# Layer-norm statistics of x moved between three stages of a fused attention and feed-forward kernel

### What is the reference?

```python
def _layernorm(x, axis=-1, eps=1e-05):
    m = jnp.mean(x, axis=axis, keepdims=True)
    v = jnp.var(x, axis=axis, keepdims=True)
    return (x - m) / jnp.sqrt(v + eps)

x = x + _L0_xattn_ref(ctx_768, _layernorm(x, axis=-1), mask_BxS2_bk0, ...)   # latent attention; it norms its latents again
x = x + _L0_ffn_ref(_layernorm(x, axis=-1), L0_ffn_clip_x, ...)              # quantised feed-forward
x = x + _L1_xattn_ref(_layernorm(x, axis=-1), ctx_768, ...)                  # attention to the context
x = x + _L1_ffn_ref(_layernorm(x, axis=-1), L1_ffn_Wg, ...)                  # routed feed-forward, 8 experts
```

### Which lines change?

The setup takes the statistics of batch 0 alone, and has a semaphore of its own for that batch's load. The latent stage takes those of batch 1 in its prologue, after the first `split_ln`, and those of batches 2 and 3 in step 14 of units 3 and 7; GpSimd takes their roots between its other work. The same step of units 11 and 15 takes the statistics of the finished batches 0 and 1 for the feed-forward stage, with the root on GpSimd at the end of the stage. The feed-forward stage takes those of batches 2 and 3 alone.

```diff
--- before.py
+++ after.py
@@ -199,7 +199,8 @@
 
     s_w = k.sem("s_w")
     s_small = k.sem("s_small")
-    s_x = k.sem("s_x")
+    s_x = k.sem("s_x0")
+    k.s_x = k.sem("s_x")
     s_ident = k.sem("s_ident")
     s_turned = k.sem("s_turned")
     s_hi = k.sem("s_hi")
@@ -219,7 +220,7 @@
             sp.dma_start(k.CT[0:C, :, :], a["ctx_768"].rearrange("b c n -> c b n")).then_inc(s_w, 16)
             xv = a["x"].rearrange("b (t p) n -> p (b t) n", p=P)
             for b in range(B):
-                sp.dma_start(k.X[:, b * TB:(b + 1) * TB, :], xv[:, b * TB:(b + 1) * TB, :]).then_inc(s_x, 16)
+                sp.dma_start(k.X[:, b * TB:(b + 1) * TB, :], xv[:, b * TB:(b + 1) * TB, :]).then_inc(k.s_x if b else s_x, 16)
             for i, name in enumerate(("L0_xattn_ln_l_g", "L0_xattn_ln_l_b")):
                 sp.dma_start(k.lng[:, i, :], a[name].rearrange("(c p) -> p c", p=P),
                               allow_slow_non_contiguous=True).then_inc(s_small, 16)
@@ -250,15 +251,8 @@
 
             pool.wait_ge(s_var, 1)
             inverse_root(pool, link, k.crstd[0:C, :], k.cvar[0:C, :], k.mhalf[0:C, 0:B])
-            mh = k.mhalf[:, 0:TB]
-            for b in range(B):
-                pool.wait_ge(s_var, b + 2)
-                rstd, var, tmp = (x[:, b * TB:(b + 1) * TB] for x in (k.rstd, k.var, k.bntmp))
-                inverse_root(pool, link, rstd, var, mh)
-                link(pool.tensor_tensor(var, var, rstd, ALU.mult))
-                link(pool.tensor_tensor(var, var, rstd, ALU.mult))
-                inverse_root(pool, link, tmp, var, mh)
-                link(pool.tensor_tensor(rstd, rstd, tmp, ALU.mult))
+            pool.wait_ge(s_var, 2)
+            x_roots(k, pool, link, 0)
 
         @block.scalar
         def _(act):
@@ -290,9 +284,8 @@
                 dve.tensor_tensor(dst["lo"][0:m, i, at:at + n], k.bank[j % NB][0:m, 0:n],
                                   f32(dst["hi"][0:m, i, at:at + n]), ALU.subtract).then_inc(s_lo, 1)
 
-            dve.wait_ge(s_x, B * 16)
-            for b in range(B):
-                x_stats(k, dve, link, s_var, b)
+            dve.wait_ge(s_x, 16)
+            x_stats(k, dve, link, s_var, 0)
             dve.wait_ge(s_small, 13 * 16)
             link(dve.tensor_scalar(k.gam[:, 0:1], k.gam[:, 0:1], float(E0) ** -0.5, None, ALU.mult))
             for dst, src in ((k.mask[:], mb[:]), (k.maskT[0:C, :], mbT[0:C, :])):
@@ -333,7 +326,7 @@
     OS = {x: sb(f"OS_{x}", [P, 2, KD, P], F32R) for x in ("hi", "lo")}
 
     names = ("z zt lnf ls pj pv qk vk ssr rn qn tc th tl cc cm cs cd mn rt rk rd sc ex av ou ot on o2 oh ol yo xa bo "
-             "dve init").split()
+             "dve init pool stat rs").split()
     s = {n: k.sem(f"a_{n}") for n in names}
     NQ = S // CH
     NS = NQ * NK
@@ -396,6 +389,7 @@
 
         @block.gpsimd
         def _(pool):
+            link = Link(pool, s["pool"])
             pool.memset(f32(KA[:, :, C:KOFF]), 0.0).then_inc(s["init"], 1)
             pool.wait_ge(s["init"], 1)
             pool.memset(f32(KB[E0:E0 + 1, :, :]), 1.0).then_inc(s["init"], 1)
@@ -416,10 +410,22 @@
                     pool.tensor_tensor(xt, xt, k.bo0[:].unsqueeze(1).broadcast_to([P, 2, D]), ALU.add)\
                         .then_inc(s["bo"], 1)
 
+            def first_roots(b):
+                pool.wait_ge(s["stat"], b)
+                x_roots(k, pool, link, b)
+                pool.sem_inc(s["rs"], 1)
+
+            first_roots(1)
             for b in range(B):
                 for j in range(NK):
                     inverse_norm(b * NK + j)
                 add_bias(b)
+                if b and b + 1 < B:
+                    first_roots(b + 1)
+            for b in range(B - 2):
+                pool.wait_ge(s["stat"], B + b)
+                sl = slice(b * TB, (b + 1) * TB)
+                inverse_root(pool, link, k.rstd[:, sl], k.var[:, sl], k.mhalf[:, 0:TB])
 
         @block.vector
         def _(dve):
@@ -428,6 +434,8 @@
             def z(pr):
                 if pr >= 1:
                     dve.wait_ge(s["zt"], pr)
+                if pr >= NP:
+                    dve.wait_ge(s["rs"], pr // NP)
                 for n in tiles_of(pr):
                     b, j = divmod(n, NK)
                     t = b * TB + j
@@ -533,6 +541,9 @@
                 if p + 1 < NP:
                     z(p + 1)
                 split_ln(p)
+                if p == 0:
+                    dve.wait_ge(k.s_x, (B - 1) * 16)
+                    x_stats(k, dve, link, s["stat"], 1)
                 for n in tiles_of(p - 1) if p else []:
                     mean_squares(n)
                 for n in tiles_of(p - 2) if p >= 2 else []:
@@ -561,6 +572,8 @@
                         norm_out(2 * u - 1)
                     if st == 13:
                         norm_out(2 * u)
+                    if st == 14 and u % H0 == H0 - 1:
+                        x_stats(k, dve, link, s["stat"], (2, 3, 0, 1)[u // H0])
                     if v < NU:
                         if st in (6, 8):
                             context_max(v, st // 2 - 3)
@@ -1101,7 +1114,8 @@
             link(pool.memset(wgq[:, :, FF0:], 0.0))
             link(pool.memset(wuq[:, :, FF0:], 0.0))
             pool.memset(wdq[:, nj, :], 0.0).then_inc(s["padded"], 1)
-            for b in range(B):
+            pool.sem_inc(s["rstd"], 2)
+            for b in range(2, B):
                 x_rstd(k, pool, link, s["stat"], s["rstd"], b)
             pool.wait_ge(s["diag"], 2)
             for j in range(J0):
@@ -1127,10 +1141,12 @@
                 dve.scalar_tensor_tensor(nmr[:, sl], k.mean[:, sl], -1.0, k.rstd[:, sl], ALU.mult, ALU.mult)\
                     .then_inc(s["nmr"], 1)
 
-            for b in range(B):
+            dve.sem_inc(s["stat"], 2)
+            for b in range(2):
+                offsets(b)
+            for b in range(2, B):
                 x_stats(k, dve, link, s["stat"], b)
-                if b:
-                    offsets(b - 1)
+            offsets(2)
             link(dve.memset(wm[:], 1.0))
 
             dve.wait_ge(s["w"], 5 * 16)
@@ -2258,6 +2274,17 @@
 
 
 
+def x_roots(k, pool, link, b):
+
+    mh = k.mhalf[:, 0:TB]
+    rstd, var, tmp = (x[:, b * TB:(b + 1) * TB] for x in (k.rstd, k.var, k.bntmp))
+    inverse_root(pool, link, rstd, var, mh)
+    link(pool.tensor_tensor(var, var, rstd, ALU.mult))
+    link(pool.tensor_tensor(var, var, rstd, ALU.mult))
+    inverse_root(pool, link, tmp, var, mh)
+    link(pool.tensor_tensor(rstd, rstd, tmp, ALU.mult))
+
+
 def program(nc, a, out):
     with ExitStack() as ctx:
         k = Core(nc, ctx)
```

### What did one profiled run look like?

How to read it: one execution, slowest core, us unless ns; L and a number is a source line. 1 busy time by engine, 2 the same in 40 slices (tenths; PEclk the granted TensorE clock), 3 DMA queues, 4 the chain that set the end, 5 groups by cost and what they waited for, 6 DMA issues and landing times.

```text
span 2788.9 us, 32340 instructions
## 1 busy us (share of the span) xinstructions
PE 2524.2 (91%) x12000; PEld 1880.0 (67%) x12004; DVE 1495.7 (54%) x2857; ACT 1319.0 (47%) x2177; POOL 274.3 (10%) x214
## 2 busy tenths in 40 slices
PE   3699999999856558887999999999999999999999
PEld 2355555555433446664788888888888888888887
DVE  5554545544388666664665555444444444444444
ACT  2355545555368224343656444444444444444444
POOL 4110110100032134431000000000000000000000
PEclk9699999999978669998999999999999999999999
DMA  2000000000000000001000000000000000000000
GB/s 87 0 1 1 1 1 1 1 1 1 13 19 1 18 2 1 2 1 37 33 12 12 12 12 12 12 12 16 12 12 12 12 12 12 12 12 5 8 23 31
DMA packets 48289, 33.95 MB, mean 12 GB/s; under 512 B 22736, under 2 KB 43652, under 8 KB 48004
## 3 DMA queue, kind: packets, MB, share of 16 engines
q1 hardware_dynamic: 48132, 31.87, 4.0%
HBM read 27.26 MB, written 4.19 MB: 11 GB/s over the span
## 4 chain that ended last, share of the span: by engine, by line
PE 52%; DVE 0%; POOL 0%; ACT 0%; issue 0%; DVEq 0%; POOLq 0%; ACTq 0%
PE psum L2213 26%; PE psum L2226 17%; PE psum L2228 9%; PE psum L2190 0%; PE psum L1019 0%; DVE X L2061 0%; PE psum L2198 0%; DVE X L2067 0%; DVE bnraw L110 0%; POOL rstd L126 0%; DVE zT_lo L1998 0%; DVE ZE L1009 0%; ACT zT_hi L2125 0%; POOL rstd L125 0%; ACT GT L2131 0%
## 5 line engine op out<-in xcount | busy, mean ns | idle before, releaser
L2226 PE MATMUL psum<-WS,hS_hi 128*128 128x512 f32 x2048 | 748.3, 399 | 0.2 <-DVE X L2067 0.2
L2037 DVE TENSOR_TENSOR hS_lo<-hF,hS_hi 128x512 fp32r<-128x512 f32 x512 | 348.4, 689 | 658.3 <-ACT hS_hi L2155 655.6
L2152 ACT ACTIVATE hF<-psum,b 128x512 f32<-128x512 f32 x512 | 353.1, 690 | 724.2 <-PE psum L2213 724.1
L2213 PE MATMUL psum<-zT_hi,WS 128*128 128x512 f32 x2048 | 643.7, 395 | 2.5 <-DVE zT_lo L1998 2.5
L2228 PE MATMUL psum<-WS,hS_lo 128*128 128x256 f32 x2048 | 573.0, 280 | 0.0
L2226 PEld LDWEIGHTS psum<-WS,hS_hi 128*128 128x128 f32 x2048 | 384.3, 188 | 100.0 <-DVE X L2067 10.4
L2228 PEld LDWEIGHTS psum<-WS,hS_lo 128*128 128x128 f32 x2048 | 386.1, 189 | 21.5
L2213 PEld LDWEIGHTS psum<-zT_hi,WS 128*128 128x128 f32 x2048 | 349.4, 188 | 70.2 <-issue 2.9
L2155 ACT ACTIVATE hS_hi<-psum,b 128x512 fp32r<-128x512 f32 x512 | 349.1, 682 | 0.0
L2213 PE MATMUL psum<-zT_lo,WS 128*128 128x512 f32 x1024 | 319.8, 393 | 0.0
L887 PE MATMUL psum<-PR,V 128*65 128x512 f32 (+1 forms) x576 | 299.1, 601 | 0.0
(11 more groups left out here) (327 smaller groups left out, 2978.8 us busy)
## 6 DMA issues: line engine op xcount, KB each, us to landing
rawe<-in_L_ffn_W_dram SPq DMA_DIRECT2D x64, 256.0 KB, 2.7
X<-in_x_dram SPq DMA_DIRECT2D x4, 1024.0 KB, 11.4
out_dram<-X SPq DMA_DIRECT2D x8, 512.0 KB, 2.9
QB<-RW SPq DMA_DIRECT2D x128, 0.5 KB, 1.7
b<-in_L_ffn_b_dram SPq DMA_DIRECT2D x1, 1024.0 KB, 7.3
H<-in_L_ffn_w_down_dram SPq DMA_DIRECT2D x1, 704.0 KB, 6.6
H<-in_L_ffn_w_gate_dram SPq DMA_DIRECT2D x1, 640.0 KB, 4.3
H<-in_L_ffn_w_up_dram SPq DMA_DIRECT2D x1, 640.0 KB, 5.5
```

What stands on the lines that cost most here:

```text
L2037: dve.tensor_tensor(hS["lo"][:, m % NH, :], hF[:, m % 2, :], f32(hS["hi"][:, m % NH, :]), ALU.subtract).then_inc(s["hs"], 1)
L2152: act.activation(hF[:, m % 2, :], bank[4 + m % 2][:], ACT.Gelu_apprx_tanh, bias=bias)
L2213: i = pe.matmul(bank[4 + m % 2][:], w1(x, e % 2, kk, f), zT[y][:, kk, c * CH:(c + 1) * CH], start=j == 0, stop=j == 5)
L2226: pe.matmul(bank[t].rearrange("p (x d) -> p x d", x=2), hS["hi"][:, m % NH, t * P:(t + 1) * P], w2_both(e % 2, f), start=f == 0, stop=False)
```

### How long did it take before?

| | before |
|---|---|
| time, median of 3 runs | 2782.42 us (2773.34 to 2787.0) |
| time of the profiled execution | 2790.63 us |
| its span | 2788.9 us |
| TensorE (PE) busy | 2524.2 us, 91% |
| VectorE (DVE) busy | 1495.7 us, 54% |
| ScalarE (ACT) busy | 1319.0 us, 47% |
| GpSimd (POOL) busy | 274.3 us, 10% |
| granted TensorE clock, mean | 0.952 |
| chain that ended last | PE 52% of the span, all other engines 0% each after rounding |
| setup / latent / feed-forward stage (from the timeline) | 0 to about 45 / 45 to 762 / 762 to 920 us |

### What happened to the run time?

Faster: a run takes 0.56% less time than it did.

| | before | after |
|---|---|---|
| time, median of 6 runs each | 2779.78 us (2773.34 to 2787.0) | 2764.36 us (2761.11 to 2768.43) |
| ratio to before | | 0.9944, 95% interval 0.9926 to 0.9962 |
| the same two kernels on another occasion | 2783.55 us (11 runs) | 2762.57 us (6 runs), ratio 0.9923, interval 0.9909 to 0.9936 |
| profiled execution: time / span | 2790.63 / 2788.9 us | 2761.32 / 2759.6 us |
| first instruction of the latent stage | 45.55 us | 29.42 us |

The change saves 15.4 us by the medians of the first comparison and 21.0 us by those of the second. The two profiled executions stand 29.3 us apart, because the profiled execution of before is slower than all six of its timed runs. So the profiles say where the time went, and the ratios say how much it is.

The account below looks back on a forecast made before the run. It took GpSimd's roots to bound the setup, VectorE the feed-forward stage's start, and nearly full TensorE the latent stage. Terms: -15.7 - 7 + 6.6 = -16.1 us, from 2782.4 to 2766.3 us, range 2756 to 2777 us.

Parts of the forecast that it names:

- The setup: End of the setup, where every engine waits for GpSimd's roots: with batch 0 alone, a gain of 15.7 us.
- free in the prologue: Latent stage's prologue: batch 1's statistics, about 4.1 us, fall into a VectorE wait of 5.9 us and should cost nothing.
- The feed-forward stage: Start of that stage, where VectorE works without a gap: two batches of statistics take 8.3 us, 7 us counted as gain.
- The price in the latent stage: Step 14 of units 3, 7, 11 and 15: moved statistics delay TensorE, 6.3 us for three plus 0.3 us, 6.6 in all.
- The 0.3 us for the last unit: Step 14 of unit 15 in the latent stage: idle time enough for the statistics, 0.3 us taken as cost.
- the limit set by ScalarE: Start of the feed-forward stage: ScalarE waits for a DMA until 772.07 us, its normed chunks then limit; 7 of 8.3 us return.
- The way to the other side: Latent stage and prologue: moved pauses keep TensorE some 25 us longer at lower clock, about 2791 us; slower by over 0.5%: 0.04.

### Why was the prediction right, and where its terms were off?

The main cause of the measured gain is the end of the setup. There all engines waited for GpSimd, which raised the variances of four batches to powers one batch after the other until 45.04 us, while one batch was needed to start. With one batch the latent stage starts at 29.42 us for 45.55, 16.1 us earlier. A kernel with this part of the change alone took 2769.17 us for 2783.45, a ratio of 0.9946 (0.9930 to 0.9962).

- **The setup, forecast 15.7 us.** The starts show 16.1 us. The forecast used the distance between the last operations of the first and the fourth batch's roots (15.2 us) and 0.5 us for a wait for the last load of x; in the trace VectorE's statistics start 0.9 us earlier (19.82 us for 20.73). That the second batch's statistics are free in the prologue was right: VectorE's wait there shrank from 5.92 to 1.63 us, and the first transposes of the finished queries start 42.6 us into the stage, for 42.8 before. With GpSimd's roots alone moved, the stage started at 38.72 us and the kernel had a ratio of 0.9976, 6.7 us less; the other 9.3 us of the start came only when the statistics left too.
- **The feed-forward stage, forecast 7 us.** It gave 8.1 us: from the stage's first instruction to the combined maximum 37.2 us for 45.3. The forecast took 8.3 us of statistics and took off 1.3 us, because ScalarE starts late, behind a DMA, and its chunks and the weights' DMA would become the limit. That step missed. ScalarE started late in both kernels (9.4 and 9.2 us into the stage), but in the kernel before it then stood idle for 8.11 us, so it had room to end earlier with VectorE. That room is used up now: ScalarE works almost without a pause. The weights had landed when VectorE came to them. With this part alone the kernel took 2776.54 us for 2783.45, a ratio of 0.9977.
- **The price in the latent stage, forecast 6.6 us.** It was 6.0 us. The reckoning for one place was 4.1 us of statistics less 2.0 us of VectorE's idle time, 2.1 us; from start to start of the matmuls around it each of the three places costs 2.0 us (4.43 us for 2.43 in the first). The 0.3 us for the last unit were not seen: from the last block of row maxima to the feed-forward stage it is 48.8 us in both kernels. With the statistics of three units taken twice the three waits grew by 11.9 us for 12.3 us of added VectorE work, so almost nothing of it is hidden once the 2 us are used up.
- **The order of VectorE's work makes this price.** The reduction's input was complete at 256.2 us and it started at 258.24, right behind the statistics. The Trainium skill, "TensorE: Matmul & The Clock Gate", section "Architectural detail: the array is 16× 32×32, not 1× 128×128", states that the queues of ScalarE and VectorE are strictly first in, first out; the trace agrees, with these 2.0 us.
- **The sum.** Forecast -15.7 - 7 + 6.6 = -16.1 us. The measured terms give -16.1 - 8.1 + 6.0 = -18.2 us. Measured were ratios of 0.9944 (0.9926 to 0.9962) and, on another occasion, 0.9923 (0.9909 to 0.9936), about 15.6 and 21.4 us of 2780. The corrected sum (a ratio of 0.9935) lies in both intervals, the forecast one (0.9942) in the first only. The three terms had the right causes, and each was too cautious, by 0.4 to 1.1 us; within them the limit set by ScalarE and the price of the last unit did not come. That the forecast's 16.1 us stand closer to the medians' 15.4 us than the corrected 18.2 us do is scatter of the runs, and so luck. The forecast time of 2766.3 us, 1.9 us above the measured 2764.36, also leaned on a median of three runs (2782.42 us) that became 2779.78 us over six.
- **The way to the other side did not come.** The forecast's strongest rival was that the moved pauses keep TensorE at its lower clock for some 25 us more, so that the kernel gets slower. In the profiles the latent stage's granted clock was 0.95 before and 0.96 after, and in the unchanged stretch behind the feed-forward's maxima 0.84 and 0.86. What differs there belongs to the executions: for the whole rest of the program behind those maxima, which is the same in all kernels run, seven profiles took between 1973.4 and 1982.1 us, and the longest and the shortest both come from kernels with moved statistics. It is about 11 us of the 29.3 us between the two profiles; the difference of the medians is 15.4 and 21.0 us.

Open is how much of each measured difference is clock. Runs of one kernel scatter by some 7 to 14 us, so terms below 3 us are read from the traces and not from the times.

### What carries over to other kernels?

Before a barrier, ask what the first instruction behind it needs. Work for later batches that stood in front of it cost its whole length here, on the slowest queue; moving that queue alone brought 6.8 of the 16.1 us. VectorE was busy for about half of the latent stage, and still 4.1 us of work moved into it cost TensorE 2.0 us where VectorE had been idle for 2.0 us, since the work delays everything behind it in the queue. The same work cost nothing where VectorE had waited 5.9 us. So read the idle time in front of the next instruction of the engine that takes the work, and not its busy share. And read a delay from start to start of the same instructions: where the profile's wait was 1.65 us, the delay was 2.0.

### What was not expected of the hardware?

Inside the dense latent stage TensorE's granted clock falls at times to 0.50, its lower level of 1.2 GHz, and not in the same way from one execution to the next. In one profile of the changed kernel it fell behind the 2.08 us wait of unit 3, as the windows view shows:

```profile
257.50:259.60 2.10, 0.03 (x1) 0.02 (x1) 1.73 (x4) 0.00 (x0) 1.28 (x2) 1.00 0.00 0
259.60:261.00 1.40, 1.39 (x5) 0.93 (x6) 0.65 (x1) 0.19 (x1) 1.16 (x4) 1.00 0.00 0
261.00:264.40 3.40, 3.40 (x6) 1.08 (x5) 0.74 (x2) 1.09 (x2) 1.99 (x3) 0.50 0.00 0
```

3.4 us at half the clock do the work of 1.7 us, so this place cost about 3.7 us with its delay of 2.0 us (an estimate from these rows). With the setup's part alone the clock fell behind a wait of 2.09 us too. But in the other profile of the same changed kernel the clock stayed up behind the same wait of 2.08 us, which ends at 262.81 us:

```profile
259.00:263.00 4.00, 1.92 (x7) 0.87 (x6) 3.32 (x11) 0.60 (x1) 1.47 (x2) 1.00 0.01 0
263.00:280.00 17.00, 17.00 (x75) 9.68 (x74) 7.99 (x14) 12.34 (x24) 2.95 (x6) 1.00 0.01 1
```

And the kernel before had two longer falls, shortly behind waits of 0.57 and 0.56 us:

```profile
226.00:236.00 10.00, 10.00 (x20) 4.61 (x20) 1.97 (x4) 2.80 (x7) 5.92 (x5) 0.52 0.00 0
390.50:400.50 10.00, 10.00 (x20) 4.57 (x18) 1.97 (x4) 2.74 (x6) 5.92 (x5) 0.50 0.00 1
```

At the place of the first one the two profiles of the changed kernel have 3.7 us at 0.55 and 10.0 us at 0.54. So a pause of 2 us was neither needed for a fall nor enough for one, and what sets it off stays open. With the statistics taken twice the clock fell to 0.50 behind all three waits of 5.6 to 6.1 us.
